# Third front of a macaron block on one core: scaled rows, Newton roots, and a new order of measure, choice and placing

## Chip, core and metric

The kernel runs on one core of a Trainium2 chip. The metric is the device time of one execution in microseconds, lower is better. The engines are PE (matrix products), DVE (VectorE), ACT (ScalarE), POOL (GpSimd) and SP (SyncE, which here only starts transfers). They run side by side, each through its own instructions in the order written, and wait for one another by semaphores.

## The reference

4096 tokens (4 sequences of 1024) of width 128 go through a mixture-of-experts layer, an attention block with a second mixture of experts, and the first layer again with the same weights:

```python
x = x + 0.5 * ffn(layernorm(x))          # router top 2 of 16 experts, and a shared expert
x = x + attn_block(layernorm(x))         # linear attention, then x + top 2 of 8 experts
x = x + 0.5 * ffn(layernorm(x))

# ffn, per token row:
logits = x @ router_w.T
top_vals, top_idx = top_k(logits, 2);  gates = sigmoid(top_vals)
h = silu(x @ gate[e]) * (x @ up[e])      # for the chosen experts e, HID = 128
moe = sum(gates * (h @ down[e]))
shared = (silu(x @ shared_gate.T) * (x @ shared_up.T)) @ shared_down.T     # width 256
```

The change concerns the front of the third line: it finishes the residual x of the second mixture (the sum of the two expert rows of each token, each times its gate), takes the layernorm, routes, and sends each normalised row to its experts' places in memory.

## The kernel before

The program is a sequence of stages, each a block in which all engines take part: front, rank and experts of the first feed-forward layer, attention, rank and experts of the second mixture, then `front_scatter` ("front3"), `ffn_scatter` and a last sum. Only front3 and two helpers of it are touched. It works in S = 8 steps; step j holds 4 tiles of 128 tokens (one of each sequence), so a tile of a step is 128x512.

Per step j, engine by engine (line numbers of the kernel before):

- SP loads the expert rows of the step (`front_pair`, two rows for each token, 512 KB) into one of 4 buffers. It waits for the arrival of step 0, then starts the next ones.
- DVE `measure(j)`, L1716: `back.add` (L341, eight operations, x += rows times gate), statistics (L1721, L1724), the negative mean and the variance plus epsilon (L1728, L1729).
- POOL `scale(j)`, L1640: root by power of -0.5 (L1645), offset (L1647).
- ACT `normalise(j)` (L1678), four operations into `front_norm`, a ring of 4 buffers.
- PE `turn(j)`, L1801 (transposes), ACT `copy_turned(j)` (L1684), PE `route(j)` (L1814, the router's logits), ACT `copy_logits(j)` (L1692). ACT also makes a second copy of the rows (L1688), since each row is sent to two experts.
- DVE `choose(j)`, L1731: top two of 16 (L272 to L278, eleven linked operations) and a running count (L1742, `front_upto`).
- PE `place(j)`, L1819: two products that count over partitions (L1824, L1825, `front_place_ps`).
- DVE `slots(j)`, L1745: reads the place product (L1754) and makes the row numbers (`front_slot_int`, L1757).
- POOL `scatter(j, k)`: eight indirect DMAs (L1652), which write the rows to `expert_rows`.

Between these, PE computes the shared expert's gate and up products (L376, L378) in 16 units, two a step from step 2 on, and ACT keeps each with a SiLU and a copy (L384, L386). A unit's product waits until the unit two before it is kept.

Order on the engines before: DVE runs measure(i), choose(i-1), slots(i-1) for i = 0 to 8. PE runs turn(i), route(i), one unit, place(i), one unit. POOL makes the roots of steps 0 and 1 first, and those of j+2 between the two halves of the scatters of j. After the last step follow the totals product (L1840), four more units, a small table on DVE, 16 blank rows written by SP and ACT, and a tanh; then the expert stage opens (SP L1890).

"Linked" means that each DVE operation signals a semaphore and the next waits for it.

Of the kernel before, what the change touches and what calls it, by code (L numbers as in the profile page):

```python
# [18 lines left out]
P = 128  # L19
D = 128  # L20
BATCH = 4
# [66 lines left out]
FAR = float(2 ** 20)  # L88

# [168 lines left out]

def top_two(nc, link, values, rev, one_hots, tops, scratch):

    same, first = scratch
    shape = list(values.shape)
    by_row = lambda ap: ap.unsqueeze(len(shape) - 1).to_broadcast(shape)
    rank = rev
    while len(rank.shape) < len(shape):
        rank = rank.unsqueeze(1)
    rank = rank.to_broadcast(shape)  # L270
    for k in range(2):
        link(nc.vector.tensor_reduce(tops[k], values, axis=AX, op=ALU.max))  # L272
        link(nc.vector.tensor_tensor(same, values, by_row(tops[k]), ALU.is_equal))
        link(nc.vector.tensor_tensor(same, same, rank, ALU.mult))
        link(nc.vector.tensor_reduce(first, same, axis=AX, op=ALU.max))
        link(nc.vector.tensor_tensor(one_hots[k], rank, by_row(first), ALU.is_equal))
        if k == 0:
            link(nc.vector.scalar_tensor_tensor(values, one_hots[0], -1e30, values, ALU.mult, ALU.add))  # L278
# [38 lines left out]
class PairRows:  # L317

    def __init__(self, s, rows, gates, depth):  # L320
# [4 lines left out]
        self.used, self.half = s.sem("pair_used"), s.sem("pair_half")  # L325
# [9 lines left out]
    def add(self, nc, vec, x, j):  # L335

        vec.wait_ge(self.arrived[j % self.depth], 16 * (j // self.depth + 1))  # L337
        for k, done in enumerate((self.half, self.used)):
# [4 lines left out]
            last.then_inc(done, 1)  # L343
            vec.wait_ge(done, j + 1)
# [1228 lines left out]
def front_scatter(nc, core, tag, combine, shared):  # L1573
# [9 lines left out]
    with Scope(nc, tag) as s, nc.Block(no_gpsimd_drain=True) as block:  # L1583
# [3 lines left out]
        var_eps = [s.sb(f"var_eps{k}", [P, BATCH]) for k in range(2)]  # L1587
        neg_mean = [s.sb(f"neg_mean{k}", [P, BATCH]) for k in range(2)]
# [20 lines left out]
        stats_ready, root_ready, scale_ready, vec_step = (s.sem(n) for n in ("stats_ready", "root_ready", "scale_ready", "vec_step"))  # L1609
# [29 lines left out]
        def _(pool):  # L1639
            def scale(j):  # L1640
                pool.wait_ge(stats_ready, j + 1)
                if j >= 2:

                    pool.wait_ge(norm_ready, j - 1)
                pool.tensor_tensor(rstd[j % 2][:], var_eps[j % 2][:], core.c("minus_half")[:, 0:BATCH], ALU.pow).then_inc(root_ready, 1)  # L1645
                pool.wait_ge(root_ready, j + 1)
                pool.tensor_tensor(offset[j % 2][:], neg_mean[j % 2][:], rstd[j % 2][:], ALU.mult).then_inc(scale_ready, 1)  # L1647

# [8 lines left out]
            scale(0)  # L1657
            scale(1)
            for j in range(S):
                pool.wait_ge(slots_ready, j + 1)  # L1660
                scatter(j, 0)
                if j + 2 < S:
                    scale(j + 2)
# [6 lines left out]
        def _(act):  # L1670
# [23 lines left out]

            for i in range(S + 3):
# [5 lines left out]
                if i < S:  # L1701
                    copy_turned(i)
                    second_copy(i)
                    copy_logits(i)
                for n in range(lo + 1, hi):
                    units.keep(nc, act, n, 0)
# [5 lines left out]
        def _(vec):  # L1712
# [3 lines left out]
            def measure(j):  # L1716

                xj = core.x[:, :, j, :]
                back.add(nc, vec, xj, j)
# [5 lines left out]
                link(last)  # L1725
                if j >= 2:
                    vec.wait_ge(scale_ready, j - 1)
                nc.vector.tensor_scalar(neg_mean[j % 2][:], mean_var[j % 2][:, :, 0], -1.0, None, ALU.mult)  # L1728
                nc.vector.tensor_scalar(var_eps[j % 2][:], mean_var[j % 2][:, :, 1], LN_EPS, None, ALU.add).then_inc(stats_ready, 1)  # L1729
# [60 lines left out]
            for i in range(S + 1):  # L1790
                if i < S:
                    measure(i)
                if i >= 1:
                    choose(i - 1)
                    slots(i - 1)
# [4 lines left out]
        def _(pe):  # L1800
# [26 lines left out]
            for i in range(S + 2):  # L1827
# [6 lines left out]
                if i < S:  # L1834
                    place(i)
                for n in range(lo + 1, hi):
                    units.product(nc, pe, core, n, 0)
                if i == S - 1:
# [348 lines left out]
```

## Time and profile before

| | |
|---|---|
| median of 3 runs | 840.58 us (837.47 to 845.62) |
| the profiled execution's own time | 843.14 us |
| its span in the trace | 841.4 us |
| busy: PE, DVE, ACT, POOL | 556.7, 385.1, 282.3, 414.9 us |
| mean granted clock of TensorE | 0.808 of full speed |
| front3, from first DVE work to the expert stage's first load | 539.27 to 664.22 us |
| POOL's scatters of front3 | 64, each 959 ns in the median |

No engine is busy for the whole span; the stages have different limits, so the busy shares of the whole say little about one stage. The rows further down are of front3 alone. The chain that ended last, as the page gives it, holds only the last sum.

### The profile page before, as it was taken

To read this page: it belongs to the slowest core of one execution; us is meant where nothing else is said; L and a number is where in the kernel's file an instruction comes from. 1 tells how busy PE (TensorE), PEld (TensorE's weight loads), DVE (VectorE), ACT (ScalarE), POOL (GpSimd) and SP (SyncE) were. 2 spreads that over 40 slices of the span, in tenths; PEclk is the share of its full clock that TensorE was granted. 3 is DMA by queue.
4 is the path that set the end of the run, shared out by engine and by line. 5 is a ranking of instruction groups with operands and counts; after the bars stand their busy time and mean duration, and the time that the engine had idled before them with its cause. 6 is when DMAs were issued, how large, how long until landed. Compare 5 with 4: busy or idle time off the path is not lost. (4 is left out here: it accounts for less than half of the span.)

```text
span 841.4 us, 10790 instructions
## 1 busy us (share of the span) xinstructions
PE 556.7 (66%) x2860; PEld 414.7 (49%) x2860; DVE 385.1 (46%) x1192; ACT 282.3 (34%) x713; POOL 414.9 (49%) x444
## 2 busy tenths in 40 slices
PE   4897877883357879982396977337667187787720
PEld 3644766661235658761274755223223175676610
DVE  5781334331457669738311211278643044343327
ACT  5653333331143576631131313033434032232210
POOL 5217556544776551100466663247776045645540
PEclk9999899997567889965599897755767598989865
DMA  7151355441111110242111110242111222222228
GB/s 209 52 165 45 105 135 139 117 132 53 41 45 41 38 39 26 63 126 62 28 44 48 40 46 28 75 135 73 47 46 54 66 80 74 80 67 80 69 73 259
DMA packets 88518, 66.12 MB, mean 79 GB/s; under 512 B 10150, under 2 KB 80939, under 8 KB 88460
## 3 DMA queue, kind: packets, MB, share of 16 engines
q1 hardware_dynamic: 75596, 40.85, 17.1%
q0 software_dynamic: 11712, 24.04, 10.0%
q8 instruction: 27, 0.44, 0.2%
q10 hardware_dynamic: 1152, 0.53, 0.2%
q14 instruction: 31, 0.25, 0.1%
HBM read 36.63 MB, written 28.75 MB: 78 GB/s over the span
## 5 line engine op out<-in xcount | busy, mean ns | idle before, releaser
L1899 POOL DMA_INDIRECT ffn_pairs<-ffn_out,ffn_target x79 | 78.2, 990 | 81.1 <-ACT ffn_out L1980 42.5
L795 POOL DMA_INDIRECT ffn_rows<-norm_rows,core_gather_id x79 | 75.7, 958 | 58.7 <-issue 18.6
L299 POOL DMA_INDIRECT attn_back<-ffn_out_rows,core_back_slot x64 | 63.0, 984 | 34.3 <-issue 18.4
L1652 POOL DMA_INDIRECT expert_rows<-front_norm,front_slot_int x64 | 62.3, 973 | 27.9 <-issue 18.2
L1927 PE MATMUL ffn_gu_ps<-core_gate_up,ffn_rows_t 128*128 x158 | 50.4, 447 | 13.4 <-issue 8.3
L1481 POOL DMA_INDIRECT moe_pairs<-moe_out,core_scatter_id x40 | 39.4, 985 | 39.3 <-DVE moe_out L1566 29.5
L824 PE MATMUL ffn_gu_ps<-core_gate_up,ffn_rows_t 128*128 x158 | 46.2, 416 | 18.6 <-issue 11.1
L1542 ACT ACTIVATE moe_hid<-moe_hid_ps,core_b 128x320 f32<-128x320 f32 x64 | 31.7, 529 | 76.1 <-PE moe_hid_ps L1515 37.1
L893 DVE TENSOR_TENSOR ffn_hid<-ffn_gate,ffn_gu_ps 128x256 f32<-128x256 f32 (+1 forms) x40 | 16.7, 418 | 86.2 <-issue 63.2
L1992 DVE TENSOR_TENSOR ffn_hid<-ffn_gate,ffn_gu_ps 128x256 f32<-128x256 f32 (+1 forms) x40 | 16.7, 417 | 85.5 <-ACT ffn_gate L1973 50.3
L1515 PE MATMUL moe_hid_ps<-moe_rows_t,core_moe_w 128*128 128x320 f32 x128 | 42.5, 485 | 19.2 <-ACT moe_hid L1542 18.5
L1471 POOL DMA_INDIRECT moe_rows<-moe_rows,core_gather_id x40 | 38.8, 970 | 24.9 <-SPq L1448 13.0
L1527 PE MATMUL moe_out_ps<-core_moe_w,moe_hid 128*128 128x128 f32 x320 | 46.5, 288 | 0.3 <-issue 0.3
L1927 PEld LDWEIGHTS ffn_gu_ps<-core_gate_up,ffn_rows_t 128*128 128x128 f32 x158 | 30.6, 215 | 23.7 <-issue 20.3
L1515 PEld LDWEIGHTS moe_hid_ps<-moe_rows_t,core_moe_w 128*128 128x128 f32 x128 | 26.5, 216 | 31.7 <-issue 25.0
L824 PEld LDWEIGHTS ffn_gu_ps<-core_gate_up,ffn_rows_t 128*128 128x128 f32 x158 | 28.3, 201 | 26.7 <-issue 24.3
L1527 PEld LDWEIGHTS moe_out_ps<-core_moe_w,moe_hid 128*128 128x128 f32 x320 | 38.8, 191 | 3.1 <-issue 0.4
L1566 DVE COPY moe_out<-moe_out_ps 128x384 f32<-128x384 f32 (+1 forms) x16 | 7.7, 490 | 71.1 <-remote 43.5
L1060 POOL TENSOR_TENSOR attn_rms<-attn_sum_sq,core_const 128x4 f32<-128x4 f32 x8 | 9.2, 1150 | 59.5 <-ACT attn_square L1121 59.5
L354 PE MATMUL ffn_down_ps<-core_shared_down,phase_shared_gates 128*128 128x128 f32 x256 | 38.1, 284 | 0.0
L1363 PE MATMUL attn_num_ps<-attn_state,attn_q_t 128*64 128x144 f32 x128 | 24.1, 343 | 16.6 <-DVE attn_state L1238 12.7
L354 PEld LDWEIGHTS ffn_down_ps<-core_shared_down,phase_shared_gates 128*128 128x128 f32 x256 | 34.2, 201 | 0.1
(275 smaller groups left out, 1353.7 us busy)
## 6 DMA issues: line engine op xcount, KB each, us to landing
ffn_rows<-expert_rows SPq DMA_DIRECT2D x79, 64.5 KB
ffn_out_rows<-ffn_out SPq DMA_DIRECT2D x39, 128.0 KB
core_moe_w<-in_w SPq DMA_DIRECT2D x8, 512.0 KB
moe_pairs<-core_zero SPq DMA_DIRECT2D x4, 1024.0 KB
front_pair<-moe_pairs SPq DMA_DIRECT2D x8, 512.0 KB, 5.0
last_pair<-ffn_pairs SPq DMA_DIRECT2D x8, 512.0 KB, 5.9
core_x<-in_x SPq DMA_DIRECT2D x8, 256.0 KB, 4.8
norm_rows<-front_norm SPq DMA_DIRECT2D x8, 256.0 KB, 2.2
```

Source lines behind the costliest of these rows:

```text
L299: pool.indirect_dma_start(out=self.got[j % self.depth][:, k, b, :], out_offset=None, in_=self.rows, in_offset=bass.IndirectOffsetOnAxis(ap ...
L354: last = nc.tensor.matmul(down_ps[:, b * D:(b + 1) * D], hid[:, h, b * P:(b + 1) * P], core.shared_down[:, h, :], start=(h == 0), stop=(h ...
L795: pool.indirect_dma_start(out=rows[i % ring][:, h, :], out_offset=None, in_=core.norm_rows, in_offset=bass.IndirectOffsetOnAxis(ap=core.ga ...
L824: last = nc.tensor.matmul(gu_ps[q % 2][:, h, :], rows_t[q % 2][:, h * P:(h + 1) * P], core.gate_up[:, expert[2 * q + h], :], start=True, s ...
L1471: pool.indirect_dma_start(out=rows[e % 2][:, t, :], out_offset=None, in_=core.moe_rows, in_offset=bass.IndirectOffsetOnAxis(ap=core.gather ...
L1481: pool.indirect_dma_start(out=core.moe_pairs, out_offset=bass.IndirectOffsetOnAxis(ap=core.scatter_id[:, n:n + 1], axis=0), in_=out[e % 2] ...
L1515: nc.tensor.matmul(hid_ps[n % 4][:, 0:half], core.w1[:, e, c * P:(c + 1) * P], rows_t[e % 2][:, h * half:(h + 1) * half], start=True, stop ...
L1527: last = nc.tensor.matmul(dst, hid[e % 2][:, c, t * P:(t + 1) * P], core.w2[:, e, c, :], start=False, stop=(c == HID_CHUNKS - 1))
L1542: nc.scalar.activation(hid[e % 2][:, c, h * half:(h + 1) * half], hid_ps[n % 4][:, 0:half], ACT.Gelu, bias=core.b1[:, bias:bias + 1]).then ...
L1652: pool.indirect_dma_start(out=core.expert_rows, out_offset=bass.IndirectOffsetOnAxis(ap=slot_int[:, j, g:g + 1], axis=0), in_=norm[j % rin ...
L1899: pool.indirect_dma_start(out=core.ffn_pairs, out_offset=bass.IndirectOffsetOnAxis(ap=target[:, n:n + 1], axis=0), in_=out[q % deep][:, h, ...
L1927: last = nc.tensor.matmul(gu_ps[q % 2][:, h, :], rows_t[q % 2][:, h * P:(h + 1) * P], core.gate_up[:, expert[2 * q + h], :], start=True, s ...
```

## The change

In front3: (1) The gate factor moves from DVE to ACT: `scale` multiplies the arrived rows in place by their gates, eight operations of 128x128, and DVE adds them with two operations of 128x512 (`add_scaled`). ACT scales steps 0 and 1 before anything else, and step i+2 after the logits copy of step i. (2) The root moves from POOL to DVE: an integer guess and three Newton turns, then the offset; with the epsilon 13 linked operations of 128x4. POOL is left with the scatters. (3) DVE's order becomes measure(0), measure(1), then choose(j), measure(j+1) (for j from 1 to 6), slots(j). (4) PE's place(j) moves behind turn(j+1), route(j+1) and a unit product; the totals product moves from loop turn 7 to 8.

```diff
+def inverse_root(nc, link, out, value, bits, scratch):
+    link(nc.vector.tensor_single_scalar(bits, value.bitcast(I32), 1, ALU.arith_shift_right))
+    link(nc.vector.tensor_scalar(out.bitcast(I32), bits, -1.0, float(ROOT_GUESS), ALU.mult, ALU.add))
+    for _ in range(3):
+        link(nc.vector.tensor_tensor(scratch, value, out, ALU.mult))
+        link(nc.vector.scalar_tensor_tensor(scratch, scratch, -0.5, out, ALU.mult, ALU.mult))
+        link(nc.vector.scalar_tensor_tensor(out, scratch, 1.5, out, ALU.add, ALU.mult))
...
+    def scale(self, nc, act, j):
+        act.wait_ge(self.arrived[j % self.depth], 16 * (j // self.depth + 1))
+        for k in range(2):
+            for b in range(BATCH):
+                t = SEQ_TILES * b + j
+                rows = self.got[j % self.depth][:, k, b, :]
+                last = nc.scalar.activation(rows, rows, ACT.Copy, scale=self.gates[:, k, t:t + 1])
+        last.then_inc(self.scaled, 1)
+
+    def add_scaled(self, nc, vec, x, j):
+        vec.wait_ge(self.scaled, j + 1)
+        for k, done in enumerate((self.half, self.used)):
+            nc.vector.tensor_tensor(x, x, self.got[j % self.depth][:, k, :, :], ALU.add).then_inc(done, 1)
+            vec.wait_ge(done, j + 1)
...
-            scale(0)
-            scale(1)
             for j in range(S):
                 pool.wait_ge(slots_ready, j + 1)
                 scatter(j, 0)
-                if j + 2 < S:
-                    scale(j + 2)
                 pool.wait_ge(copied, j + 1)
                 scatter(j, 1)
...
+            back.scale(nc, act, 0)
+            back.scale(nc, act, 1)
             for i in range(S + 3):
...
                     copy_logits(i)
+                if i + 2 < S:
+                    back.scale(nc, act, i + 2)
...
-                back.add(nc, vec, xj, j)
+                back.add_scaled(nc, vec, xj, j)
...
+                link(nc.vector.tensor_scalar(var_eps[:], mean_var[j % 2][:, :, 1], LN_EPS, None, ALU.add))
                 if j >= 2:
-                    vec.wait_ge(scale_ready, j - 1)
-                nc.vector.tensor_scalar(neg_mean[j % 2][:], mean_var[j % 2][:, :, 0], -1.0, None, ALU.mult)
-                nc.vector.tensor_scalar(var_eps[j % 2][:], mean_var[j % 2][:, :, 1], LN_EPS, None, ALU.add).then_inc(stats_ready, 1)
+                    vec.wait_ge(norm_ready, j - 1)
+                inverse_root(nc, link, rstd[j % 2][:], var_eps[:], root_bits[:], root_scratch[:])
+                nc.vector.scalar_tensor_tensor(offset[j % 2][:], mean_var[j % 2][:, :, 0], -1.0, rstd[j % 2][:], ALU.mult, ALU.mult
+                                               ).then_inc(scale_ready, 1)
+                vec.wait_ge(scale_ready, j + 1)
...
-            for i in range(S + 1):
-                if i < S:
-                    measure(i)
-                if i >= 1:
-                    choose(i - 1)
-                    slots(i - 1)
+            measure(0)
+            measure(1)
+            for j in range(S):
+                choose(j)
+                if 1 <= j < S - 1:
+                    measure(j + 1)
+                slots(j)
...
-                if i < S:
-                    place(i)
+                if 1 <= i <= S:
+                    place(i - 1)
                 for n in range(lo + 1, hi):
                     units.product(nc, pe, core, n, 0)
-                if i == S - 1:
+                if i == S:
```

DVE before, from the end of choose(1) to the first operation of choose(2); the numbers behind the tiles are their buffers, so `picks1` is an odd step's:

```order
L1742 SCALAR_TENSOR_TENSOR front3_upto1<-core_const,front3_picks1 128x144
L1750 CAST front3_norm1<-core_const 128x8
L1754 TENSOR_TENSOR front3_chosen<-front3_place_ps,front3_picks1 128x128
L1756 TENSOR_REDUCE front3_slot<-front3_chosen 128x8
L1757 CAST front3_slot_int<-front3_slot 128x8
L341 SCALAR_TENSOR_TENSOR core_x<-front3_pair3,core_moe_gates,core_x 128x128 x8
L1721 BN_STATS front3_stats1<-core_x 128x6 x4
L1724 BN_AGGR front3_mean_var1<-front3_stats1 128x2 x4
L1728 TENSOR_SCALAR front3_neg_mean1<-front3_mean_var1 128x4
L1729 TENSOR_SCALAR front3_var_eps1<-front3_mean_var1 128x4
L1735 COPY front3_picks0<-front3_upto1 128x16
```

DVE of the change, from the end of the same choose(1) to the slots of step 1; the lines L268 to L270 stand there three times in a row:

```order
L1767 SCALAR_TENSOR_TENSOR front3_upto1<-core_const,front3_picks1 128x144
L374 TENSOR_TENSOR core_x<-core_x,front3_pair2 128x4x128 x2
L1743 BN_STATS front3_stats0<-core_x 128x6 x4
L1746 BN_AGGR front3_mean_var0<-front3_stats0 128x2 x4
L1748 TENSOR_SCALAR front3_var_eps<-front3_mean_var0 128x4
L265 TENSOR_SCALAR front3_root_bits<-front3_var_eps 128x4
L266 TENSOR_SCALAR front3_rstd0<-front3_root_bits 128x4
L268 TENSOR_TENSOR front3_root_scratch<-front3_var_eps,front3_rstd0 128x4
L269 SCALAR_TENSOR_TENSOR front3_root_scratch<-front3_root_scratch,front3_rstd0 128x4
L270 SCALAR_TENSOR_TENSOR front3_rstd0<-front3_root_scratch,front3_rstd0 128x4
...
L1752 SCALAR_TENSOR_TENSOR front3_offset0<-front3_mean_var0,front3_rstd0 128x4
...
L1779 TENSOR_TENSOR front3_chosen<-front3_place_ps,front3_picks1 128x128
```

Before, step 2 was measured ahead of choose(1), and behind choose(1) stood its slots and the measure of step 3 (`pair3`); now step 2 (`pair2`) is measured behind choose(1) and ahead of slots(1).

PE before, from the turn of step 2 (`norm2`) to the route of step 3 (`norm3`); `picks0` is here step 2's choice:

```order
L1806 MATMUL front3_t0<-core_const,front3_norm2 128x128 x4
L1814 MATMUL front3_logits_ps<-core_ffn_router,core_a1 128x16 x4
L376 MATMUL front3_gate_ps0<-core_a1,core_shared_gate 128x512
L378 MATMUL front3_up_ps0<-core_a1,core_shared_up 128x512
L1824 MATMUL front3_place_ps<-front3_upto0,core_ones16 128x128
L1825 MATMUL front3_place_ps<-front3_picks0,core_const16 128x128
L376 MATMUL front3_gate_ps1<-core_a1,core_shared_gate 128x512
L378 MATMUL front3_up_ps1<-core_a1,core_shared_up 128x512
L1806 MATMUL front3_t1<-core_const,front3_norm3 128x128 x4
L1814 MATMUL front3_logits_ps<-core_ffn_router,core_a1 128x16 x4
```

PE of the change, from the turn of step 3 (`norm3`) to that of step 4 (`norm0`), with the same place product of step 2 (`picks0`) in it:

```order
L1832 MATMUL front3_t1<-core_const,front3_norm3 128x128 x4
L1840 MATMUL front3_logits_ps<-core_ffn_router,core_a1 128x16 x4
L407 MATMUL front3_gate_ps0<-core_a1,core_shared_gate 128x512
L409 MATMUL front3_up_ps0<-core_a1,core_shared_up 128x512
L1850 MATMUL front3_place_ps<-front3_upto0,core_ones16 128x128
L1851 MATMUL front3_place_ps<-front3_picks0,core_const16 128x128
L407 MATMUL front3_gate_ps1<-core_a1,core_shared_gate 128x512
L409 MATMUL front3_up_ps1<-core_a1,core_shared_up 128x512
L1832 MATMUL front3_t0<-core_const,front3_norm0 128x128 x4
```

Step 2's place product stood ahead of step 3's turn, and now stands behind step 3's turn, route and one unit.

## Rows read from the trace of the kernel before

**Rows 1.** Timeline of POOL: start us, us, engine, line, operation, tiles, count [idle before].

```profile
559.68 1.03 POOL L1652 DMA_INDIRECT expert_rows<-front_norm,front_slot_int  x1 [5.86 <-DVE front_slot_int L1757]
...
563.61 0.96 POOL L1652 DMA_INDIRECT expert_rows<-front_norm,front_slot_int  x1 [0.30 <-issue]
...
566.15 1.04 POOL L1652 DMA_INDIRECT expert_rows<-front_norm,front_slot_int  x1 [0.17 <-issue]
...
651.40 0.96 POOL L1652 DMA_INDIRECT expert_rows<-front_norm,front_slot_int  x1 [0.30 <-issue]
```

**Rows 2.** Timeline of DVE (columns as in rows 1): one step, and the last one's start.

```profile
572.43 0.20 DVE L1735 COPY front_picks<-front_upto 128x16 f16<-128x16 f16 x1
...
576.19 0.16 DVE L1750 CAST front_norm<-core_const 128x8 int32<-128x8 f32 x1
576.76 0.38 DVE L1754 TENSOR_TENSOR front_chosen<-front_place_ps,front_picks 128x128 f32<-128x128 f32 x1 [0.41 <-PE front_place_ps L1825]
...
577.71 2.33 DVE L341 SCALAR_TENSOR_TENSOR core_x<-front_pair,core_moe_gates,core_x 128x128 f32<-128x128 f32 x8
...
581.57 0.19 DVE L1735 COPY front_picks<-front_upto 128x16 f16<-128x16 f16 x1
...
628.66 0.20 DVE L1735 COPY front_picks<-front_upto 128x16 f16<-128x16 f16 x1
```

**Rows 3.** Timeline of ACT: normalise and logits copy of step 2; first table load.

```profile
566.02 1.65 ACT L1678 ACTIVATE front_norm<-core_x,front_offset,front_rstd 128x128 f32<-128x128 f32 x4 [3.89 <-POOL front_offset L1647]
...
571.45 0.22 ACT L1692 ACTIVATE front_logits<-front_logits_ps 128x64 f32<-128x64 f32 x1 [1.46 <-issue]
...
579.12 1.28 ACT L384 ACT_TABLE_LOAD   x1
```

**Rows 4.** A stretch (us, busy by engine, PEclk, DMA share, GB/s); then timeline of PE.

```profile
566.00:572.00 6.00, 3.99 (x15) 3.05 (x16) 5.30 (x21) 2.98 (x7) 4.63 (x5) 0.50 0.15 44
...
569.52 1.89 PE L1814 MATMUL front_logits_ps<-core_ffn_router,core_a 128*128 128x16 f32 x8 [0.69 <-ACT core_a L1684]
571.25 2.06 PE L376 MATMUL front_gate_ps<-core_a,core_shared_gate 128*128 128x512 f32 x2
...
576.33 0.29 PE L1824 MATMUL front_place_ps<-front_upto,core_ones 128*128 128x128 f16 x1 [1.32 <-DVE front_upto L1742]
...
576.52 2.01 PE L376 MATMUL front_gate_ps<-core_a,core_shared_gate 128*128 128x512 f32 x2
...
580.04 0.78 PE L1806 MATMUL front_t<-core_const,front_norm 128*128 128x128 f32 x4
```

**Rows 5.** Timeline of PE with the clock high, step 5.

```profile
605.41 1.06 PE L1814 MATMUL front_logits_ps<-core_ffn_router,core_a 128*128 128x16 f32 x8 [0.69 <-issue]
...
607.27 1.02 PE L378 MATMUL front_up_ps<-core_a,core_shared_up 128*128 128x512 f32 x2
```

**Rows 6.** Groups of instructions by line (busy us, mean ns); then timeline of DVE, linked operations.

```profile
L1559 DVE TENSOR_TENSOR core_x<-core_x,core_a 128x512 f32<-128x512 f32 x8 | 5.6, 699 | 0.0
...
646.75 0.17 DVE L1773 TENSOR_TENSOR front_left<-front_count,front_ahead 80x16 f32<-80x16 f32 x1
646.95 0.17 DVE L1774 SCALAR_TENSOR_TENSOR front_inside<-front_ahead,front_left 80x16 f32<-80x16 f32 x1
```

**Rows 7.** Timeline of DVE: the first operations of steps 0 and 1.

```profile
543.20 2.31 DVE L341 SCALAR_TENSOR_TENSOR core_x<-front_pair,core_moe_gates,core_x 128x128 f32<-128x128 f32 x8 [3.75 <-DMA front_pair<-moe_pairs]
...
548.53 2.32 DVE L341 SCALAR_TENSOR_TENSOR core_x<-front_pair,core_moe_gates,core_x 128x128 f32<-128x128 f32 x8 [1.43 <-DMA front_pair<-moe_pairs]
```

**Rows 8.** Timeline of PE, then of SP: the front's end.

```profile
640.94 0.29 PE L1824 MATMUL front_place_ps<-front_upto,core_ones 128*128 128x128 f16 x1 [3.89 <-issue]
...
648.49 1.02 PE L376 MATMUL front_gate_ps<-core_a,core_shared_gate 128*128 128x512 f32 x2
...
650.21 1.02 PE L376 MATMUL front_gate_ps<-core_a,core_shared_gate 128*128 128x512 f32 x2
...
664.22 16.52 SPq L1890 DMA_DIRECT2D ffn_rows<-expert_rows  x15
```

More of the change, by code:

```diff
@@ L88 @@
 FAR = float(2 ** 20)
+ROOT_GUESS = 0x5F375A00
 def constants():
@@ L324, in __init__ @@
         self.arrived = [s.sem(f"pair_arrived{k}") for k in range(depth)]
-        self.used, self.half = s.sem("pair_used"), s.sem("pair_half")
+        self.used, self.half, self.scaled = s.sem("pair_used"), s.sem("pair_half"), s.sem("pair_scaled")
     def load(self, sp, j):
@@ L1586, in front_scatter @@
         mean_var = [s.sb(f"mean_var{k}", [P, BATCH, 2]) for k in range(2)]
-        var_eps = [s.sb(f"var_eps{k}", [P, BATCH]) for k in range(2)]
-        neg_mean = [s.sb(f"neg_mean{k}", [P, BATCH]) for k in range(2)]
+        var_eps, root_scratch = s.sb("var_eps", [P, BATCH]), s.sb("root_scratch", [P, BATCH])
+        root_bits = s.sb("root_bits", [P, BATCH], I32)
         rstd = [s.sb(f"rstd{k}", [P, BATCH]) for k in range(2)]
@@ L1607, in front_scatter @@
         units = SharedUnits(s, *shared)
-        stats_ready, root_ready, scale_ready, vec_step = (s.sem(n) for n in ("stats_ready", "root_ready", "scale_ready", "vec_step"))
+        scale_ready, vec_step = (s.sem(n) for n in ("scale_ready", "vec_step"))
         norm_ready, copied, turned, turn_copied, logits_done, logits_read = (
@@ L1639, in _ @@
         def _(pool):
[L1640 to L1647, printed above, removed]
             def scatter(j, k):
```

## Prediction

> **What bounds it now.** I read the timelines of the third front engine by engine, POOL first, then DVE, then ACT and PE; the page's chain of waits covers only the last sum, 2% of the span, so it says nothing about this place. The front runs from about 539 us to the transfer at 664.22 that opens the third expert stage [rows 8]; nothing outside it is edited. From its first scatter at 559.68 to the end of the 64th at 652.36, POOL waits for data only once between steps: it issues scatters at 0.96 + 0.30 = 1.26 us each, and before the fifth scatter of a step it makes the roots of a later step, which stretches 1.26 to 2.54, so 1.28 a time [rows 1]. A normalise on ACT waits for those roots, which stand in POOL's queue behind scatters. So POOL sets the pace: VectorE begins its choices on average every (628.66 - 572.43) / 5 = 11.25 us, although a step costs it only 9.14 us when nothing is late [rows 2].
>
> **The intended gain.** Six POOL scale pairs after the first slots go away, 6 x 1.28 = 7.7 us of POOL. That is worth something only while POOL stays the bound. The question is what loop the new order makes.
>
> **The new loop.** Before, VectorE measured step j+1 ahead of the choice of j, so ACT and PE could normalise and turn j+1 while VectorE chose j. Now the sequence on VectorE is choose(j), measure(j+1), slots(j), choose(j+1). And on PE the place product of j, which slots(j) needs, now stands behind turn(j+1), route(j+1) and one pair of 512-column shared products. Turn(j+1) needs normalise(j+1), which needs measure(j+1), which comes after choose(j). Each link waits for the one before it, with no second step in flight. The six passes from choose(1) to choose(7) all have this form. One pass:
>
> 1. Choose, from its first copy to the next VectorE instruction: 576.19 - 572.43 = 3.76 us [rows 2].
> 2. Measure. The two adds of 128x512: nearest row is a VectorE add of this very shape and type, 0.70 us [rows 6], with 0.03 between linked operations 1.46. Statistics and the two small old operations: 581.57 - 577.71 - 2.36 = 1.50 [rows 2], 2.36 being the old eight adds with their gap. The small operations are now 13 linked ones (epsilon, two for the guess, nine for three Newton turns, the offset) and I count the old pair as one, so 12 more at a pitch of 646.95 - 646.75 = 0.20 [rows 6]: 2.40. Sum 5.36, against 3.86 before. The two integer operations have no row of this shape; never below the 0.17 of a small operation, and I allow double, which would add 0.4 a pass.
> 3. VectorE to ACT: 0.1, an estimate from the 0.03 to 0.1 between linked rows.
> 4. Normalise start to route start: 569.52 - 566.02 = 3.50 [rows 3, 4]. In this lie normalise, turn and the copy of the turned rows, one after another.
> 5. Route to the shared product behind it: 571.25 - 569.52 = 1.73; the gate and up products 580.04 - 576.52 = 3.52; place product to the slots' first operation 576.76 - 576.33 = 0.43 [rows 2, 4]. Sum 5.68.
> 6. Slots after that: 577.71 - 576.76 = 0.95 [rows 2].
>
> 3.76 + 5.36 + 0.10 + 3.50 + 5.68 + 0.95 = **19.35 us a pass**, against 11.25. POOL's eight scatters, 10.1 us, then finish long before the next slots; its saved 1.28 is covered by idle time and worth nothing.
>
> **The clock inside the pass.** The stretch 566 to 572 has a granted clock of 0.50, that is 1.2 GHz, after PE had sat idle between single steps [rows 4]; where PE had been fed by back-to-back products, route start to the end of the up product took 608.29 - 605.41 = 2.88 us [rows 5] instead of 1.73 + 3.52 = 5.25. In the new loop PE ends its second product and then has nothing for some 7 to 9 us (slots, choose and measure, normalise), so I take the slow rows as far as the first pair. The fast ones would make the pass 19.35 - 2.37 = 16.98. The Trainium skill's page "TensorE: Matmul & The Clock Gate", section "What's actually happening", says that the throttled state is the default and that activity releases it, so an idle array comes back at 1.2 GHz; by that the pass is the slow one, by the fast rows 16.98. The trace agrees in the stretch quoted.
>
> **The start.** Rows of step 0 are in at 543.20 and of step 1 at 548.53 [rows 7]. Scaling is eight ACT operations of 128x128; four such normalises took 1.65 [rows 3], so 3.3. Scale(0) ends 546.5, measure(0) 551.9, measure(1) 557.2; scale(1) ends 551.8 and costs nothing, since measure(0) covers it. Normalise(0) starts at 552.0 and its logits are copied 571.67 - 566.02 = 5.65 later [rows 3], 557.65. Scale(2) stands ahead of normalise(1) on ACT: 560.95. Then route, place and slots of step 0, which now stands behind turn(1) but has no unit products: 3.50 + 1.73 + 0.43 + 0.95 = 6.6, so choose(1) starts at 567.6 and the first scatter about there instead of 559.68 [rows 1].
> The Trainium skill's page "VectorE: DVE Perf Modes", section on the TRN2 errata, prices a ScalarE operation at (224 + elements) cycles of 1.2 GHz, an estimate of 0.29 us for 128 elements and 2.35 for eight. Scale(0) and scale(2) would then save 1.9 us on this path; this case's rows give 1.65 / 4 = 0.41 for the same shape, so I keep 3.3.
>
> **The end.** Choose(7) starts at 567.6 + 6 x 19.35 = 683.7, plus 1.3 for the one table load, which falls between normalise(3) and the copy of its turned rows [rows 3]: 685.0. Place(7) follows 576.33 - 572.43 = 3.90 later [rows 2, 4]: 688.9, against 640.94 [rows 8], **+47.9**. Behind place(7) PE had five unit product pairs, and now has three, at 650.21 - 648.49 = 1.72 each [rows 8]: **-3.4**. The last keeps, the blank rows and the tanh follow as before. POOL's last eight scatters end near 701, before the blank transfers. Sum **+44.5 us**. On the profiled execution's 843.14 this gives 887.6; on the median 840.58, from which the three runs lie 3.1 below to 5.0 above, **885**.
>
> **Rivals.**
> A. The clock rises inside most passes. For it: the array is fast in the last unit products, 8 us after a gap of 3.89 [rows 8]. Against it: here the gap is twice that and comes in every pass, and turn, route and first pair are what follows it. 6 x 2.37 less: 871. The cases in between fill the stretch to 885.
> B. The change does what it is laid out for: turns run ahead, VectorE never waits. Then a step costs 3.76 + 5.36 + 1.1 = 10.2, choose(7) starts at 567.6 + 61.3 = 628.9, place(7) at 632.8, -8.1, and -3.4 of units: -11.5. But 64 scatters from 567.6 at 1.26 end at 648.3, 4.1 ahead of 652.36. So 829 to 836, take **832**. It decides if place(j) need not wait for turn(j+1); PE takes its matmuls in the order written, so nothing speaks for it but POOL's 64 scatters at 1.26 [rows 1], which would be its floor.
> C. Place slips ahead but the choice still waits for its logits: 3.76 + 5.36 + 0.1 + 5.65 = 14.9 a pass, 26.7 less than the forecast: 858.
> D. Worse: the second unit product of a step waits for a keep that stands behind the new scale on ACT, and this, with integer operations at double price, reaches the loop. The ACT work of a pass is some 9 us of 19, so I bound it by 1.3 a pass: 893.
>
> **Chances.** Forecast with its neighbours (875 to 889) 0.70, A 0.16, D 0.07, C 0.04, B 0.03. Range 868 to 893: it takes in A with 3 us for cheaper small operations, and D; C and B and the far tails stay out. A measurement of this kernel tells about 1% from no change. Faster by over 1% is half of B or more, 0.02; within 1% 0.01; slower 0.97.
>
> **What would show it.** Right: L1760 starts 17 to 20 us apart from step 1 on; VectorE waits for the place product 8 to 9 us in each of slots 1 to 6; POOL idle near 9 us after each eight scatters; PE at 0.50 for turn, route and first pair; choose(1) at 567 to 568; front end near 709. Step 2 is wrong if the time from the first add to the offset is not 5.1 to 5.8. Wrong as a whole: L1760 starts 10 to 11 us apart, with POOL issuing without pause (B), or 15 apart (C), or 17 apart with the clock up (A).

## The result and the profile after

The changed kernel takes **881.5 us** (median of four runs, 873.72 to 896.62) against 841.04 (four runs, 837.47 to 845.62): a ratio of **1.0447**, 95% interval 1.0342 to 1.0552, slower (the ratio leaves out the run of 896.62, more than 1.5% above the fastest). In a later comparison it took 888.07 against 842.93, ratio 1.0554 (1.0479 to 1.063). The prediction was 885.

| | before | after, profiled | after, second profile |
|---|---|---|---|
| time of the profiled execution / its span, us | 843.14 / 841.4 | 873.72 / 872.0 | 888.16 / 886.4 |
| start of the third front (SP's first pair load) | 539.17 | 522.03 | 536.31 |
| front, to SP's load of `ffn_rows` | 125.05 | 174.25 | 174.87 |
| from there to the end of the span | 177.2 | 175.7 | 175.2 |

The front itself became 49.2 and 49.8 us longer. In the first profile of after the untouched stages ahead of it took 17.1 us less than in before, so the span grew by only 49.2 - 17.1 - 1.5 = 30.6; in the second by 49.82 - 2.86 - 1.95 = 45.0. Times within the front are therefore given from its start where two kernels are compared.

The page of after, its span and the engines' busy time:

```profile
span 872.0 us, 10870 instructions
...
PE 552.1 (63%) x2860; PEld 414.4 (48%) x2860; DVE 393.0 (45%) x1232; ACT 300.7 (34%) x777; POOL 410.6 (47%) x428
```

The longest waits of after between 522 and 697 us (engine, tile and line that waited, what ended it: us in total, times, longest):

```profile
POOL expert_rows L1674 <- DVE front_slot_int L1782: 84.8, 7, 28.6
...
ACT front_norm L1696 <- issue: 62.9, 6, 12.7
DVE front_chosen L1779 <- PE front_place_ps L1851: 59.8, 8, 10.2
PE front_t L1832 <- issue: 59.4, 6, 11.8
```

ACT's normalise, DVE's slots and PE's turn each wait some 60 us, six times about 10, and POOL does the same beside its wait for the first slots. No engine is busy throughout; the ring of waits, in which each engine waits for another, sets the time.

One pass on DVE in after, choose(3) to choose(4) (the line of the choice's first copy is L1760, as L1735 in [rows 2]):

```profile
588.41 0.20 DVE L1760 COPY front_picks<-front_upto 128x16 f16<-128x16 f16 x1
...
592.18 1.39 DVE L374 TENSOR_TENSOR core_x<-core_x,front_pair 128x512 f32<-128x512 f32 x2
...
597.35 0.16 DVE L1752 SCALAR_TENSOR_TENSOR front_offset<-front_mean_var,front_rstd 128x4 f32<-128x4 f32 x1
...
606.79 0.38 DVE L1779 TENSOR_TENSOR front_chosen<-front_place_ps,front_picks 128x128 f32<-128x128 f32 x1 [9.07 <-PE front_place_ps L1851]
...
607.73 0.20 DVE L1760 COPY front_picks<-front_upto 128x16 f16<-128x16 f16 x1
```

The same pass on ACT:

```profile
597.55 1.65 ACT L1696 ACTIVATE front_norm<-core_x,front_offset,front_rstd 128x128 f32<-128x128 f32 x4 [10.38 <-issue]
...
602.98 0.22 ACT L1710 ACTIVATE front_logits<-front_logits_ps 128x64 f32<-128x64 f32 x1 [1.46 <-PE front_logits_ps L1840]
603.10 2.43 ACT L367 ACTIVATE front_pair<-front_pair,core_moe_gates 128x128 f32<-128x128 f32 x8
```

On PE, and in the table by stretches (us, busy by engine, PEclk, DMA share, GB/s), answering [rows 4]:

```profile
599.25 1.12 PE L1832 MATMUL front_t<-core_const,front_norm 128*128 128x128 f32 x4 [9.53 <-issue]
601.05 1.89 PE L1840 MATMUL front_logits_ps<-core_ffn_router,core_a 128*128 128x16 f32 x8 [0.69 <-ACT core_a L1702]
602.78 2.05 PE L407 MATMUL front_gate_ps<-core_a,core_shared_gate 128*128 128x512 f32 x2
...
606.33 0.31 PE L1850 MATMUL front_place_ps<-front_upto,core_ones 128*128 128x128 f16 x1
```

```profile
598.00:608.00 10.00, 8.06 (x20) 4.73 (x21) 1.11 (x5) 6.78 (x19) 0.80 (x2) 0.50 0.04 13
```

And on POOL, where [rows 1] shows no pause between steps:

```profile
607.98 0.96 POOL L1674 DMA_INDIRECT expert_rows<-front_norm,front_slot_int  x1 [9.20 <-DVE front_slot_int L1782]
...
617.13 0.96 POOL L1674 DMA_INDIRECT expert_rows<-front_norm,front_slot_int  x1 [0.30 <-issue]
```

The pass takes 607.73 - 588.41 = 19.32 us and can be read off from one end to the other: choose 3.77, measure until ACT starts 5.37, normalise to route 3.50, route to place 5.28, place to slots 0.46, slots 0.94. The choices begin 19.33, 20.40, 19.32, 19.28, 19.32 and 19.32 apart; 20.40 is the pass that holds the table load.

### The profile page after: what moved, and what is told of

Same layout as the page of the kernel before. It is cut to its first block and busy times, and to the rows that moved or that the text cites. A ratio compares the mean times of both kernels' runs of the same rounds, so it can differ in the third digit from the quotient of the medians.

```text
span 872.0 us, 10870 instructions
## 1 busy us (share of the span) xinstructions
PE 552.1 (63%) x2860; PEld 414.4 (48%) x2860; DVE 393.0 (45%) x1232; ACT 300.7 (34%) x777; POOL 410.6 (47%) x428
## 3 DMA queue, kind: packets, MB, share of 16 engines
q1 hardware_dynamic: 75596, 40.85, 16.6%
## 5 line engine op out<-in xcount | busy, mean ns | idle before, releaser
L1925 POOL DMA_INDIRECT ffn_pairs<-ffn_out,ffn_target x79 | 80.8, 1022 | 76.1 <-ACT ffn_out L2006 39.3
L1832 PE MATMUL front_t<-core_const,front_norm 128*128 128x128 f32 x32 | 8.9, 434 | 83.7 <-issue 59.4
L855 PE MATMUL ffn_gu_ps<-core_gate_up,ffn_rows_t 128*128 x158 | 45.3, 411 | 18.3 <-issue 10.7
L1512 POOL DMA_INDIRECT moe_pairs<-moe_out,core_scatter_id x40 | 39.8, 996 | 32.3 <-DVE moe_out L1597 20.6
L1546 PE MATMUL moe_hid_ps<-moe_rows_t,core_moe_w 128*128 128x320 f32 x128 | 43.1, 492 | 12.9 <-ACT moe_hid L1573 9.0
L1832 PEld LDWEIGHTS front_t<-core_const,front_norm 128*128 128x128 f32 x32 | 5.7, 217 | 88.4 <-issue 63.9
L855 PEld LDWEIGHTS ffn_gu_ps<-core_gate_up,ffn_rows_t 128*128 128x128 f32 x158 | 27.9, 197 | 25.9 <-issue 23.4
L1942 PE MATMUL ffn_t_ps<-core_const,ffn_rows 128*128 128x128 f32 x79 | 17.1, 301 | 33.7 <-DMA ffn_rows<-expert_rows 25.4
```

The costliest lines, as they stand in the source:

```text
L855: last = nc.tensor.matmul(gu_ps[q % 2][:, h, :], rows_t[q % 2][:, h * P:(h + 1) * P], core.gate_up[:, expert[2 * q + h], :], start=True, s ...
L1512: pool.indirect_dma_start(out=core.moe_pairs, out_offset=bass.IndirectOffsetOnAxis(ap=core.scatter_id[:, n:n + 1], axis=0), in_=out[e % 2] ...
L1546: nc.tensor.matmul(hid_ps[n % 4][:, 0:half], core.w1[:, e, c * P:(c + 1) * P], rows_t[e % 2][:, h * half:(h + 1) * half], start=True, stop ...
L1925: pool.indirect_dma_start(out=core.ffn_pairs, out_offset=bass.IndirectOffsetOnAxis(ap=target[:, n:n + 1], axis=0), in_=out[q % deep][:, h, ...
```

## Experiments

"Front" is the time from SP's first pair load to its load of `ffn_rows`, 125.05 in before and 174.25 in after; "spacing" is the distance between the first copies of two choices, from choose(1) to choose(7). Such a copy can stand ahead of a wait for the logits, above all in the last choice, so a single short spacing says little. Where a run is named "one execution" it has one time; in experiments 5 to 7 the kernel before beside it has one too, and their argument rests on the traces. Each edit is made to the changed kernel, unless it says otherwise.

**1. DVE's order alone put back.**

```diff
-            measure(0)
-            measure(1)
-            for j in range(S):
-                choose(j)
-                if 1 <= j < S - 1:
-                    measure(j + 1)
-                slots(j)
+            for i in range(S + 1):
+                if i < S:
+                    measure(i)
+                if i >= 1:
+                    choose(i - 1)
+                    slots(i - 1)
```

> The change with VectorE's old order (measure(i), choose(i-1), slots(i-1)); PE's place(j) stays behind turn(j+1), route(j+1) and a unit. Theory (one loop through all engines): choose(j) leaves the loop, since it now runs while ACT and PE turn j+1. What is left is measure, normalise, turn, route, unit, place, slots: 5.3 + 0.1 + 9.2 + 0.95 = 15.5 us from one picks copy to the next, front some 23 us shorter than with the change. Rival (the added work on VectorE and ACT is what costs): the spacing stays near 19.3. Rival (the order of VectorE alone is at fault): the spacing falls to VectorE's own 10.2 to 11.

Measured: 858.87 us, one execution, against 836.99. Front 150.96, spacing 15.2 to 15.6 (16.65 with the table load; the last is 9.85, since no measure stands ahead of choose(7)). Timeline of DVE, the slots of one step:

```profile
604.62 0.38 DVE L1779 TENSOR_TENSOR front_chosen<-front_place_ps,front_picks 128x128 f32<-128x128 f32 x1 [5.32 <-PE front_place_ps L1850]
...
610.97 0.20 DVE L1760 COPY front_picks<-front_upto 128x16 f16<-128x16 f16 x1
```

The wait for place fell from 9.07 to 5.32. Choosing no longer stands in the loop (-3.8 a pass); the place product still comes behind turn, route and unit of the next step.

**2. PE's place alone put back.**

```diff
-                if 1 <= i <= S:
-                    place(i - 1)
+                if i < S:
+                    place(i)
```

(The totals product goes back from turn S to S - 1 with it.)

> The change with PE's old order (place(j) ahead of turn(j+1)); VectorE keeps choose, measure(j+1), slots(j). Theory: place, unit and slots leave the loop; left are choose, measure, and the way to the logits: 3.76 + 5.3 + 0.1 + 5.65 = 14.8 us a step, front some 27 us shorter than with the change. Rival (only PE's order is at fault): 10.2 to 11 us a step. Rival (the added work costs): 19.3 stays.

Measured: 857.59, one execution, against 836.99. Front 144.23, spacing 14.4 to 14.7 but for the first (12.8) and the one with the table load (15.8). Timeline of DVE, one step:

```profile
596.09 1.39 DVE L374 TENSOR_TENSOR core_x<-core_x,front_pair 128x512 f32<-128x512 f32 x2
...
602.44 0.21 DVE L1760 COPY front_picks<-front_upto 128x16 f16<-128x16 f16 x1
607.10 0.22 DVE L286 TENSOR_REDUCE core_tops<-front_logits 128x4 f32<-128x64 f32 x1 [4.46 <-ACT front_logits L1710]
```

The slots no longer wait for the place product, but for 0.42 us at the first and the last; the stall of 9 us became one of 4.5 for the logits, as rival C described it. So with PE's new order but not DVE's (experiment 1) the front is 25.9 longer than before, with DVE's but not PE's (2) 19.2, with both 49.2.

**3. Both orders put back** (the edits of 1 and 2); scaling on ACT and roots on DVE stay.

> Both orders as before the change; only the work is moved (scaling on ACT, roots on VectorE, POOL scatters alone). Theory: the moved work is not what costs. A step is 10.5 to 11 us against 11.25 before, the first scatter some 3 us later, so the whole within 1% of the kernel before, 835 to 842 us. Rival (the added work costs): most of the 40 us stays, 870 or more.

Measured: 847.37 (845.15 to 850.64, four runs) against 836.99, ratio 1.0122 (1.0055 to 1.0189). The time expected was 835 to 842, so this came out above it. Front 134.42. The spacing is uneven: 10.7, 14.87, 11.5, 16.55, 11.6, and a last copy after 5.3 that then waits 6.15 for its logits. The two orders therefore make 174.25 - 134.42 = 39.8 of the 49.2. Of the remaining 9.4, 4.4 is a later first choice (28.44 after the front's start, 24.07 in before), 2.9 lie between that choice and place(7), and 2.1 behind it. The rest isn't the 13 small operations of a step: they would show in every step alike, and experiment 8 has them too without such steps.

**4. One turn further ahead.** If the fault is that no second step is in flight, measuring j+2 should repair it.

```diff
-                if 1 <= j < S - 1:
-                    measure(j + 1)
+                if j + 2 < S:
+                    measure(j + 2)
```

> The change with one number altered: VectorE measures step j+2, not j+1, between choose(j) and slots(j), so turn(j+1) on PE can start before choose(j) is done. Theory: no wait is left in the loop but the engines' own work: 10.2 us a step on VectorE, 10.1 on POOL; POOL's 64 scatters set the floor. 40 to 50 us shorter than the change, 828 to 840 us. Rival (place behind turn, route and unit is itself the bound): 15 us a step. Rival (the added work costs): 19 us a step.

Measured: 852.32 (844.46 to 855.36, four runs), ratio 1.0159 (1.0072 to 1.0247). The expectation of 828 to 840 was missed, and whether this kernel is 2% slower than before isn't settled by the interval. Front 135.90; three spacings are 10.4, two are 16.3 and the last 13.7. So the loop does close when a step is in flight (10.4 is near rival B's 10.2), but not in all steps. In a step of 16.28, DVE, then ACT and PE:

```profile
573.89 0.22 DVE L288 TENSOR_TENSOR front_same<-front_same,core_const 128x64 f32<-128x64 f32 x1
574.60 0.22 DVE L289 TENSOR_REDUCE front_first<-front_same 128x4 f32<-128x64 f32 x1 [0.49 <-DVE front_same L288]
...
578.14 0.22 DVE L289 TENSOR_REDUCE front_first<-front_same 128x4 f32<-128x64 f32 x1 [1.18 <-DVE front_same L288]
...
585.97 0.17 DVE L1748 TENSOR_SCALAR front_var_eps<-front_mean_var 128x4 f32<-128x4 f32 x1 [2.46 <-remote]
```

```profile
583.83 0.22 ACT L1710 ACTIVATE front_logits<-front_logits_ps 128x64 f32<-128x64 f32 x1 [6.72 <-remote]
```

```profile
576.65 1.07 PE L1840 MATMUL front_logits_ps<-core_ffn_router,core_a 128*128 128x16 f32 x8 [1.22 <-ACT core_a L1702]
```

The logits that ACT copies at 583.83 were done on PE at 577.72, six microseconds before. And DVE, between operations that wait only for the one before, pauses 0.49 and 1.18, where the same pair stands 0.03 apart in after. Such pauses (rows of the DVE timeline with over 0.2 us of idle time released by DVE itself) are 15 in this kernel, 8.1 us in all, 17 and 9.4 us in experiment 3, and none in before, in after and in experiments 1, 2 and 5 to 9.

Where they stand can be read off. In experiment 3, DVE and POOL:

```profile
573.84 0.22 DVE L289 TENSOR_REDUCE front_first<-front_same 128x4 f32<-128x64 f32 x1 [0.50 <-DVE front_same L288]
574.55 0.44 DVE L290 TENSOR_TENSOR front_picks<-core_const,front_first 128x64 f16<-128x64 f32 x1 [0.49 <-DVE front_first L289]
575.25 0.27 DVE L292 SCALAR_TENSOR_TENSOR front_logits<-front_picks,front_logits 128x64 f32<-128x64 f16 x1 [0.27 <-DVE front_picks L290]
...
579.51 0.44 DVE L290 TENSOR_TENSOR front_picks<-core_const,front_first 128x64 f16<-128x64 f32 x1 [0.48 <-DVE front_first L289]
579.98 0.46 DVE L1767 TENSOR_TENSOR_SCAN front_upto<-core_const,front_picks 128x144 f16<-128x144 f32 x1
```

```profile
576.50 0.97 POOL L1674 DMA_INDIRECT expert_rows<-front_norm,front_slot_int  x1 [0.30 <-issue]
582.12 1.29 POOL L1674 DMA_INDIRECT expert_rows<-front_norm,front_slot_int  x1 [4.65 <-DVE front_slot_int L1782]
```

POOL had issued 16 scatters without a break from 556.56 on; the first pause comes in their second half, and the last ends 2.0 us after the last of them. It is so with every pause of this kind in experiments 3, 4 and 10: they begin 11 us or more after POOL started a run of at least 16 scatters without a break and are over 2.5 us after its end; in 10 the last ones go on into a further eight scatters, which follow the 16 after 0.9 us. In after and in experiments 1, 2 and 5 to 8 POOL breaks off after each eight until the last two steps; in before, root operations stand between each eight as long as roots are to be made. The paused operations start 0.70 to 0.72 us apart, or twice that (573.84, 574.55, 575.25 above). This is what the traces have in common, and no experiment was made on it; by what way a long run of scatters would hold up DVE isn't shown.

**5. One Newton turn instead of three** (the root's refinement is left out for two thirds).

```diff
-    for _ in range(3):
+    for _ in range(1):
```

> The change with one Newton turn instead of three: six operations of 128x4 fewer in each measure. It leaves out two thirds of the root's refinement. Theory (measure lies in the loop with nothing beside it): each of the six passes gets shorter by all six operations, 6 x 0.20 = 1.2 us, so 18.1 to 18.2 us instead of 19.3, front 7 to 9 us shorter. Rival (measure is covered by ACT or PE work): spacing unchanged within 0.2.

Measured: 871.61, one execution, against 842.14. Spacing 18.0 to 18.1 instead of 19.32 (18.7 with the table load, 17.6 at the last), front 164.32. Six operations fewer took 1.2 off a pass, 0.20 each: they lie on the ring.

**6. Place ahead of the unit product.**

```diff
-                if hi > lo:
-                    units.product(nc, pe, core, lo, 0)
                 if 1 <= i <= S:
                     place(i - 1)
+                if hi > lo:
+                    units.product(nc, pe, core, lo, 0)
```

> The change with place(j) moved ahead of the first unit product on PE, still behind turn(j+1) and route(j+1). Theory (the unit at 1.2 GHz stands in the loop): each pass loses the unit's 3.5 us, spacing 15.8, front some 21 us shorter. Rival (place waits for something else, or the clock was up): 1.9 us or less a pass.

Measured: 859.04, one execution, against 842.14. Spacing 15.74, front 153.18. DVE, the end of one pass:

```profile
602.47 0.38 DVE L1779 TENSOR_TENSOR front_chosen<-front_place_ps,front_picks 128x128 f32<-128x128 f32 x1 [5.46 <-PE front_place_ps L1851]
...
603.41 0.20 DVE L1760 COPY front_picks<-front_upto 128x16 f16<-128x16 f16 x1
```

19.32 - 15.74 = 3.58 is the unit product at the granted clock of 0.50, 3.52 in the sum. One pair of shared products ahead of the place product costs 21 us of front.

**7. POOL's last scatters held until the blank rows are written.** In after the eight blank transfers of ACT and of SP run beside POOL's scatters; in before ACT's start after the last scatter, and of SP's only the first ones run beside them.

```diff
+                if j == S - 1:
+                    pool.wait_ge(blanked, 16 * FFN_EXPERTS)
```

> The change with POOL's last eight scatters held until the 16 blank rows have landed. In the changed kernel the eight blank transfers took ACT 16.5 us and SP 20.3 us to issue, against 8.4 and 11.3 before. Theory (they are slow because POOL's scatters run at the same time): ACT's eight take 8 to 10 us, SP's below 14; the front as a whole is longer, since the last scatters then come after. Rival (they are slow by where they stand, whatever POOL does): 16 and 20 us stay.

Measured: 879.54, one execution, against 842.14. ACT and SP issue the blanks, in after and then here:

```profile
676.09 16.49 ACTq L1657 DMA_DIRECT2D expert_rows<-front_blank  x8
...
672.96 20.34 SPq L1657 DMA_DIRECT2D expert_rows<-front_blank  x8
...
696.28 15.32 SPq L1916 DMA_DIRECT2D ffn_rows<-expert_rows  x14
```

```profile
679.12 7.80 ACTq L1657 DMA_DIRECT2D expert_rows<-front_blank  x8
...
675.97 10.58 SPq L1657 DMA_DIRECT2D expert_rows<-front_blank  x8
```

The same issues take 7.80 and 10.58 instead of 16.49 and 20.34. SP's first was still issued beside step 6's scatters, which end at 678.80, and its second follows only at 680.25; the other seven take 6.3 us. The front is longer in all (178.02), since the scatters now come last.

**8. Roots on DVE alone**, the scaling and both orders as in before.

> The kernel before with the roots alone moved from POOL to VectorE (13 linked operations); gates stay on VectorE, both orders old. Theory (the slow orders are the whole loss, the moved work is near neutral): VectorE's step grows from 9.1 to 11.5 us when nothing is late, POOL's shrinks from 11.4 to 10.1; within 1% of before, at most 5 us slower. Rival (roots on VectorE are what makes the version with both moves and old orders 1.2% slower): 8 to 12 us slower than before.

Measured: 841.31 (833.88 to 844.47, ten runs) against 842.93 (25 runs), ratio 0.9983 (0.9934 to 1.0032). Front 127.94, spacing 11.5 to 11.7 but for the last copy, which stands ahead of a wait for its logits. POOL now pauses 1.7 us between steps: the loop through DVE has become the pace, at nearly what POOL's was (8 x 1.26 + 1.28 = 11.4).

**9. Scaling on ACT alone**, made to the kernel before.

```diff
+            back.scale(nc, act, 0)
+            back.scale(nc, act, 1)
...
+                if i + 2 < S:
+                    back.scale(nc, act, i + 2)
...
-                back.add(nc, vec, xj, j)
+                back.add_scaled(nc, vec, xj, j)
```

> The kernel before with the gates alone moved to ACT (eight operations of 128x128 a step there, two adds of 128x512 on VectorE); roots stay on POOL, both orders old. Theory: POOL still sets 11.4 us a step, the first scatter comes some 2 to 3 us later because ACT scales step 0 and step 2 ahead of normalises; 0 to 4 us slower than before. Rival (the scaling in ACT's queue is what costs): 8 to 12 us slower.

Measured: 842.38 (836.02 to 848.39, ten runs), ratio 1.0035 (0.9988 to 1.0081). Front 129.23. Taking 0.9 us of DVE off every step is worth nothing while POOL sets the pace. Place(7) does come 4.0 us earlier in the front than in before (97.75 after its start, 101.77 in before), but the way from there to the load of `ffn_rows` takes 31.5 instead of 23.3: POOL issues its last 20 scatters without a break here, and ACT and PE stand still for up to 4.3 us at a time beside them.

**10. Experiments 4 and 6 together**, the form that comes nearest to what the change is laid out for.

> The version that measures two steps ahead, with place(j) also moved ahead of the first unit product on PE. If PE's unit ahead of place is what holds its 16 us steps, these fall to 10.4 and the whole is 6 to 12 us below the two-ahead version, about 840 to 846. If they come from stalls of several engines at once, which the order of PE does not touch, it stays within 3 us of the two-ahead version.

Measured: 853.54 (842.99 to 855.99, ten runs), ratio 1.0109 (1.0061 to 1.0157). Front 137.80, spacing 10.4 but for two steps of 16.6 and 16.3 and a last one of 10.8; 20 pauses of the kind of experiment 4, 11.4 us. That the place product stands first doesn't remove the long steps, which speaks against PE's order as their cause. No ordering of the changed kernel that was tried reaches before.

**11. The changed kernel again**, beside experiments 8 to 10.

> The changed kernel itself beside these, to have its distance from before on the same chip: 38 to 48 us slower than before.

Measured: 888.07 (885.93 to 891.27, four runs). Spacing 19.32, front 174.87: the front repeats within 0.6 us, while its start moved by 14.3.

## Why the prediction was right, and where it was not

**The pass (right).** 19.35 was forecast, 19.32 measured. Term by term, forecast then measured: choose 3.76, 3.77; measure with the hand-over 5.46, 5.37; normalise to route 3.50, 3.50; route to place 5.25, 5.28; place to slots 0.43, 0.46; slots 0.95, 0.94. The experiments move it by the terms taken out: 3.8 for the choice (1), 3.58 for the unit (6), 1.2 for six small operations (5), 4.6 where the pass ends with the logits (2, forecast under rival C as 14.9, measured 14.7). The integer operations cost 0.17 as all others; the doubled price of rival D is out.

**The pace before (misread).** The 11.25 us from choice to choice was read from the copies. The copy of choose(7) at 628.66 stands ahead of a long wait:

```profile
637.12 0.22 DVE L272 TENSOR_REDUCE core_tops<-front_logits 128x4 f32<-128x64 f32 x1 [8.26 <-ACT front_logits L1692]
```

From the first reduction of choose(2) at 572.51 to this one it is 12.9 us a step. The forecast isn't touched, since its sum was taken from place(7) at 640.94; but on this reading a pass grew by 6.4 us and not by 8.1, and POOL's 8 x 1.26 + 1.28 = 11.4 isn't the whole of a step before.

**The clock (right).** Turn, route and first pair ran at a granted clock of 0.50, 1.2 GHz, as PE had been idle 9.53 us ahead of them; rival A is out. The Trainium skill's page "TensorE: Matmul & The Clock Gate", section "What's actually happening", has the throttled state as the default; the trace agrees in the stretch 598 to 608.

**The start (a term mis-sized).** Choose(1) came 26.65 us after the start of the front and not 28.4. Eight ACT scalings take 2.43, where I had put 3.3 from four normalises, and two of these groups are on the path: 2 x 0.87 = 1.74, all of the difference. The normalise is an Identity with a bias per row beside its scale, the scaling a Copy with a scale alone; the same shape was the wrong nearest row. Which of the two differences costs the 0.11 us an operation isn't separated here. The Trainium skill's page "VectorE: DVE Perf Modes", section on the TRN2 errata, gives an estimate of 2.35 for the eight, which I had set aside; the measured 2.43 is on its side.

**Place(7)** was forecast 149.7 after the start (688.9 - 539.17) and stood at 669.56 - 522.03 = 147.5; 1.75 of this is the start.

**The end (the term that was wrong).** "The last keeps, the blank rows and the tanh follow as before." They didn't. From place(7) to the load of `ffn_rows` I had 664.22 - 640.94 - 3.4 = 19.9 and it took 696.28 - 669.56 = 26.7. I had placed POOL's last scatters before the blank transfers; in fact POOL scatters until 685.95, while ACT's blanks begin at 676.09 and SP's at 672.96. I had counted eight scatters behind place(7), but step 6's eight are issued only from choose(7) on, 3.7 us before place(7), and stand ahead of them:

```profile
665.89 0.97 POOL L1674 DMA_INDIRECT expert_rows<-front_norm,front_slot_int  x1 [9.19 <-DVE front_slot_int L1782]
...
676.07 0.97 POOL L1674 DMA_INDIRECT expert_rows<-front_norm,front_slot_int  x1 [0.30 <-issue]
...
684.98 0.97 POOL L1674 DMA_INDIRECT expert_rows<-front_norm,front_slot_int  x1 [0.30 <-issue]
```

So the last eight start 6.5 us after place(7), where in before it was 1.6 (642.56 - 640.94), and ACT, with two units fewer to keep, comes to its blanks sooner. In before ACT and SP issued them so:

```profile
653.00 8.38 ACTq L1626 DMA_DIRECT2D expert_rows<-front_blank  x8
...
646.14 11.34 SPq L1626 DMA_DIRECT2D expert_rows<-front_blank  x8
```

Run beside the scatters they take nearly twice as long. With these 8.38 and 11.34 both would have ended by 684.5, POOL's last scatter would have been the last thing and the load would have come some 2.9 after it (2.98 after the blanks in after), at 688.9: 7.4 earlier, which is the whole miss of 6.8 and a little more. Experiment 7 shows that it is the scatters that hold the issues up; the 7.4 itself is worked out, not run. Over all profiles, ACT's eight take 7.7 to 8.4 us where POOL has finished (before, 2, 3, 7, 8, 9), 15.4 to 16.5 where it still scatters (after twice, 1, 4, 5, 6), and 9.96 in 10, where the scatters end 3.9 us into them.

**The sum.** Forecast for the front +44.5, measured +49.2: -1.7 from the start, a few tenths from the passes, +6.8 from the end. The measured time stands 3.5 below the forecast median in the first comparison and 3.1 above in the second, and the profiles show where such a difference comes from: the untouched stages ahead of the front started it at 522.03 in one and 536.31 in the other. That part of the agreement is luck, and the 45.0 of the second profile against the forecast 44.5 owes something to 4.9 us gained in the stages around the front.

**Why it isn't faster even with the order repaired (open in part).** Rival B would have needed a step in flight. Experiments 4 and 10 give it one, and most steps then take 10.4 us, which is POOL's 8 x 1.27 = 10.2 and a little more. What stands against it: the start is later than before by 3.6 to 3.8 us (scaling and roots ahead of the first choice), and two steps of about 16.4 that hold pauses of several engines at once. Such pauses stand in experiment 3's long steps as well. All of them fall into the second half of a run of 16 or more scatters without a break, or into the 2.5 us behind it (experiment 4), and the slow blank transfers of after stand in just such a run, of 16 from 665.89 on. That the two have one cause is likely but was not tried, and how the scatters would hold up other engines is open.

## What to carry to other kernels

Write a software pipeline's loop down as a ring: for each wait, which instruction must have been issued before it on its engine. If the ring passes once through every engine between two starts of the same step, the period is the sum of all its links, and moving an instruction past another engine's wait costs the whole of what stands between, however idle every engine looks. Before leaving a tail "as before", ask which engine that used to be finished will still be issuing transfers beside it. And when a change takes the breaks out of a long run of indirect transfers, look at what the other engines do in its second half.

## What the runs showed of the hardware

- **Plain transfers are issued late beside a run of POOL's indirect ones.** Eight transfers of the blank rows took 16.49 us to issue on ACT and 20.34 on SP with scatters running, 7.80 and 10.58 with all but the first free of them. It isn't an even half pace: ACT's were issued at 676.09, 677.31, 680.84 and 688.58, and the rest 0.4 and then about 1.1 us apart, once POOL's last scatter (685.95) was 2.6 us past. That may hold, but it doesn't make their issue independent of the scatters in time. Full DMA engines aren't the reason: their mean busy share is 0.26 in the slow stretch of after and 0.40 in the fast one of experiment 7.

```profile
676.00:688.00 12.00, 0.00 (x0) 0.00 (x0) 0.83 (x4) 0.00 (x0) 7.75 (x8) 0.69 0.26 83
...
679.00:687.00 8.00, 0.00 (x0) 0.00 (x0) 0.83 (x4) 0.03 (x1) 0.00 (x0) 0.78 0.40 116
```

- **Pauses on several engines at once.** In experiments 3, 4 and 10 linked DVE operations stand 0.2 to 1.2 us apart instead of about 0.03, and in 4 ACT starts 6 us after the product it needs. They fall in the second half of POOL's runs of 16 and more scatters without a break, whether PE works (experiment 4, 576 to 581) or is idle (experiment 3, 574 to 580); before, after and the other variants have none on DVE in this front. Whether the profiler itself or the signals between engines make them stays open.
- **Untouched stages differ between executions.** The stages ahead of the front took 522.03 to 539.17 us in these profiles. Between 400 and 520 us the granted clock of PE was 0.85 in before and 0.90 in after, in the same untouched stages, though not at quite the same instructions. Why isn't shown.
